# A two-layer graph attention kernel: the adjacency transposed on VectorE in 32x32 blocks of 4-byte words, and layer 1's sums combined on VectorE instead of GpSimd

## The chip, the cores and the metric

The kernel runs on one core of one Trainium2 chip. The metric is the device time of one execution in microseconds (us). Engines are named as in the profile: PE is TensorE, DVE is VectorE, ACT is ScalarE, POOL is GpSimd, SP is SyncE. A queue with a q behind its name (SPq, POOLq) is that engine's instruction queue, where DMAs are issued and semaphores waited for.

## The reference

The input is a matrix x of 8192 nodes by 128 features and a sparse 0/1 adjacency of 8192 by 8192 int32 (268 MB). Two attention layers follow each other, each as `x = x + layer(relu(layernorm(x)), adj, ...)`:

```
# layer 0: 2 heads of 64
s1, s2 = per-node, per-head scores from h @ W1.T, h @ W2.T
e   = leaky_relu(s1[i] + s2[j], 0.2), masked where adj[i, j] != 1
att = softmax over j;  out[i] = sum_j att[i, j] * (h @ W3.T + b3)[j]
# layer 1: 8 heads of 16
h_heads = (h @ W_w.T + W_b); scores = leaky_relu(s_src[i] + s_dst[j] + a_b, 0.2), masked where adj[i, j] == 0
out = elu(softmax(scores) @ h_heads + h)
```

The kernel never forms a softmax matrix. Since exp(leaky_relu(s1 + s2)) is a product of a factor of i and a factor of j, with one pair of factors where s1 + s2 > 0 and another where it is < 0, it needs only 0/1 masks (adjacency AND sign of s1 + s2), multiplied on PE with the values of node j that carry the factor of j, and afterwards scales the sums by the factors Ai and Ci of node i. The values are cut into three bf16 parts (`PARTS`), so that the products keep f32 precision. A mask is fp8, and it is the stationary operand (the weights) of the matmul.

## The kernel before, in words

There are four stages, with a barrier of all engines (`phase_over`) between the first three and their successors.

**Prologue of layer 0** (`pro_sync`, `pro_pool`, `pro_dve`, `pro_act`, `pro_pe`). x is loaded in eight pieces, normalised, transposed on PE and multiplied with the weights. Then the values `V32` of each pair of 128-node blocks (32 groups `g`) are multiplied with their factors on POOL (lines 389 to 391: two tensor_tensor of 256 elements and one small copy), and DVE and ACT cut them into the three parts (`cut` and `parts`; DVE lines 444 and 448, ACT lines 524 and 527). POOL runs ahead by up to six groups. Behind its products POOL issues the first four adjacency DMAs (`early0_pool`), then drains for the barrier.

**Main part of layer 0** (`main0_*`). The 8192 nodes i are cut into 16 chunks of 512, and the nodes j of each chunk into 16 groups of 4 blocks of 128. For each group ACT makes 6 of 8 sign masks (`side0`, line 669) and DVE 2 (`compare0`, line 723); DVE ANDs them with the transposed adjacency (`keep_minus0`, line 740) and XORs to get the other side (`make_plus0`, line 745); PE runs 64 matmuls of 195 columns (line 789). Four mask slots (`SLOTS`) lie between DVE and PE: `masks_free0` lets DVE and ACT run that far ahead. Per chunk the adjacency comes in 4 pieces of 4 groups: POOL loads them from DRAM by software DMA, which casts int32 to fp8 (`load0`, line 658), two buffers deep; SP transposes them as pairs of bytes with DMA transposes (`piece`, line 805), four for each piece, and stores the transposed bytes to `adjT8` for layer 1. At the end of a chunk ACT and DVE copy the eight PSUM banks to `stage0` (line 687), and POOL combines the chunk before in four calls of `norm` (lines 862 to 877), which stand on its queue between the loads: load 0, load 1, norm 0, load 2, norm 1, load 3, norm 2, norm 3. PE's sixteen chunks are one hardware loop (`pe.Fori`).

**Prologue of layer 1.** The same functions again. First DVE normalises the last chunk of layer 0 (`norm_last`), ACT stores it, and only SP's eighth load of x1 waits for that store (`x1_last`).

**Main part of layer 1** (`main1_*`). Four spans of 2048 nodes i; each has eight sweeps, one for each head, over 16 groups of 4 blocks j. In a group ACT makes 2 or 3 sign masks of 2048 elements (`side1_act`, line 939; 38 in a sweep), DVE the other 1 or 2 (`compare1`, line 957; 26 in a sweep), DVE ANDs the group's masks with the adjacency (`keep1`, line 970), and PE runs 8 matmuls of 408 columns and 64 of 102 columns (lines 1061 and 1068). In groups 0 and 1 of the next sweep DVE takes the sums out of PSUM (`take_sums`, line 986); then POOL combines them with Ai and Ci in eight instructions (`sweep`, lines 1133 to 1140), and after eight sweeps DVE normalises (`normalise1`, lines 1000 to 1008, in group 6 of the next span). The masks lie in memory as pairs: the four blocks of a group are two pairs, and the byte of a column n stands at 2n of its pair, so one mask instruction writes every second byte and PE reads weights with a step of 2 bytes.

**Last phase** (`fin_*`). Eight pieces are loaded, finished with elu and the residual on DVE and ACT, and stored by SP, one DMA for each.

## Time and profile before

| | |
|---|---|
| median of 3 runs | 4238.77 us (4227.17 to 4380.54) |
| profiled execution, its own time | 4234.09 us |
| its span, first to last instruction | 4232.4 us |
| mean granted TensorE clock | 0.958 |
| PE busy / DVE / ACT / POOL | 90% / 84% / 81% / 31% of the span |
| HBM read | 871.76 MB |

The span is the time from the first to the last instruction; the execution's own time lies 1.7 us above it. Busy shares are averages over stages with different limits. In time: the first prologue ends at about 165 us, layer 0's matmuls run from 178.6 to 1667 us, the second prologue reaches to 1820 us, the sweeps of layer 1 to about 4170 us, and the rest is the last phase. An instruction's mean duration overlaps with the start of the next one by about 0.08 us on DVE, so a sum of durations is a little more than the busy time. Matmul ends are modelled, so PE's time per matmul is best read from windows.

### The profile page before, as it was taken

Reading aid. Unit: us, or ns where it says so; the run is one execution under the profiler, and the core shown is the slowest. Engines: PE = TensorE matmul, PEld = TensorE weight load, DVE = VectorE, ACT = ScalarE, POOL = GpSimd, SP = SyncE. Lnnn points to the kernel's source line nnn. Section 1 sums busy time; section 2 is a strip of 40 time slices with the busy share of each in tenths; the row PEclk is TensorE's granted clock in tenths of the full one; section 3 lists DMA queues with packets and bytes.
Section 4 is the critical chain, followed back from the end, with each engine's and each line's share of the span. In section 5 each row is a group of like instructions: output and inputs, shape, how many; then the busy total and the mean of one; then the engine's idle time right before and its main releaser. Section 6 shows DMA issues by size and latency. Waiting matters only on the chain.

```text
span 4232.4 us, 128357 instructions
## 1 busy us (share of the span) xinstructions
PE 3790.2 (90%) x53730; PEld 3369.2 (80%) x53730; DVE 3553.4 (84%) x3055; ACT 3443.6 (81%) x3105; POOL 1304.8 (31%) x1322
## 2 busy tenths in 40 slices
PE   4399999999999997469999999999899999999994
PEld 3399999999999997357878778787788887787883
DVE  7566565666666566889999999999999999999998
ACT  4466666666666664589999999999899999999994
POOL 6334334444434343612121211212121221212120
PEclk8699999999999998789999999999999999999997
DMA  1699998899999885257777777777677777777776
GB/s 45 85 146 155 143 160 147 138 142 156 156 143 145 149 146 123 77 178 245 248 253 248 243 242 253 247 248 254 220 258 247 254 246 234 250 248 252 247 244 225
DMA packets 613400, 829.57 MB, mean 196 GB/s; under 512 B 285166, under 2 KB 294128, under 8 KB 600112
## 3 DMA queue, kind: packets, MB, share of 16 engines
q1 hardware_dynamic: 569528, 733.56, 57.2%
q0 software_dynamic: 37728, 78.39, 17.4%
q10 hardware_dynamic: 5538, 8.85, 0.9%
q8 instruction: 464, 7.60, 0.7%
q14 instruction: 142, 1.16, 0.1%
HBM read 871.76 MB, written 83.17 MB: 226 GB/s over the span
## 4 chain that ended last, share of the span: by engine, by line
PE 73%; DVE 13%; issue 6%; ACT 3%; DMA 2%; POOL 2%; SPq 1%; POOLq 1%; DVEq 0%; ACTq 0%
PE bank L789 31%; PE bank L1068 28%; PE bank L1061 12%; DVE work L970 4%; DVE work L957 3%; ACT work L939 2%; POOL work L389 1%; SPq L805 1%; DVE work L444 1%; PE bank L578 1%; POOLq L204 1%; DVE Xt L448 1%; DMA work<-in_adj 1%; DMA work<-adjT 1%; DVE work L986 1%
## 5 line engine op out<-in xcount | busy, mean ns | idle before, releaser
L939 ACT ACTIVATE work<-work,s_all 128x2048 int8<-128x2048 f32 x1216 | 2304.2, 1994 | 41.4 <-PE bank L1068 35.6
L1068 PEld LDWEIGHTS bank<-Xt,work 128*128 128x128 fp8e4 x32768 | 1533.5, 97 | 198.1 <-issue 131.1
L1068 PE MATMUL bank<-Xt,work 128*128 128x102 bf16 x32768 | 1571.2, 208 | 87.3 <-DVE work L970 83.6
L789 PE MATMUL bank<-Xt,work 128*128 128x195 bf16 x16384 | 1436.0, 249 | 119.5 <-DVE work L745 70.4
L789 PEld LDWEIGHTS bank<-Xt,work 128*128 128x128 fp8e4 x16384 | 1424.6, 98 | 130.9 <-issue 123.8
L669 ACT ACTIVATE work<-work,s_all 128x512 int8<-128x512 f32 x1536 | 967.5, 713 | 423.5 <-PE bank L789 377.0
L970 DVE TENSOR_TENSOR work<-work 128x2048 int32<-128x2048 int32 x512 | 1210.9, 2365 | 6.2 <-ACT work L939 6.2
L957 DVE TENSOR_SCALAR work<-work,s_all 128x2048 fp8e4<-128x2048 f32 x832 | 1076.0, 1324 | 9.5 <-DMA work<-s_rows 5.0
L1061 PE MATMUL bank<-Xt,work 128*128 128x408 bf16 x4096 | 831.0, 344 | 50.7 <-PEq L1045 36.8
L740 DVE TENSOR_TENSOR work<-work 128x1024 int32<-128x1024 int32 x256 | 339.1, 1324 | 499.5 <-DMA work<-work 261.0
L1061 PEld LDWEIGHTS bank<-Xt,work 128*128 128x128 fp8e4 x4096 | 367.7, 96 | 317.4 <-issue 55.5
L1133 POOL TENSOR_TENSOR x_in<-x_in,Ai 128x272 f32<-128x272 f32 x32 | 48.7, 1522 | 1801.4 <-DVE work L986 1801.4
L745 DVE TENSOR_TENSOR work<-work 128x1024 int32<-128x1024 int32 x256 | 326.9, 1277 | 0.1
L723 DVE TENSOR_SCALAR work<-work,s_all 128x512 fp8e4<-128x512 f32 x512 | 272.5, 574 | 54.3 <-PE bank L789 27.8
L862 POOL TENSOR_TENSOR work<-work,Ai 128x390 f32<-128x390 f32 x60 | 51.9, 865 | 490.7 <-ACT work L687 487.4
L658 POOL DMA_DIRECT2D work<-in_adj x128 | 94.4, 740 | 247.4 <-DMA work<-work 175.8
L389 POOL TENSOR_TENSOR work<-work 128x256 f32<-128x256 f32 x128 | 109.0, 871 | 62.4 <-ACT work L514 42.3
L687 ACT COPY work<-bank 128x390 f32<-128x390 f32 x64 | 26.3, 498 | 107.3 <-PE bank L789 107.3
L578 PE MATMUL bank<-wcat,work 128*128 128x132 f32 (+1 forms) x256 | 44.2, 348 | 65.7 <-DVE work L454 65.6
L578 PEld LDWEIGHTS bank<-wcat,work 128*128 128x128 f32 x256 | 42.9, 253 | 66.9 <-DVE work L454 66.9
L1135 POOL TENSOR_TENSOR work<-work,Ai 128x272 f32<-128x272 f32 x32 | 84.9, 2653 | 0.0
L864 POOL TENSOR_TENSOR w<-work 128x390 f32<-128x390 f32 x60 | 73.6, 1226 | 10.7 <-POOL work L863 10.7
(109 smaller groups left out, 1578.7 us busy)
## 6 DMA issues: line engine op xcount, KB each, us to landing
work<-adjT SPq DMA_DIRECT2D x512, 1024.0 KB, 5.3
work<-in_adj POOLq DMA_DIRECT2D x128, 512.0 KB, 13.2
adjT<-work SPq DMA_DIRECT2D x64, 1024.0 KB, 5.3
work<-s_rows SPq DMA_DIRECT2D x32, 1024.0 KB, 7.9
work<-s_rows ACTq DMA_DIRECT2D x16, 512.0 KB, 6.7
work<-x_dram SPq DMA_DIRECT2D x16, 512.0 KB, 6.7
work<-in_x SPq DMA_DIRECT2D x8, 512.0 KB, 9.8
work<-work SPq DMA_TRANSPOSE x256, 4.8
```

Source lines behind the costliest of these rows:

```text
L389: pool.tensor_tensor(o[:, :, :, t, 0:HD], Vv.rearrange("p b (h d) -> p b h d", h=H), bc(bexp[:, bl, 0:H, t], HD), ALU.mult)
L578: last = nc.tensor.matmul(bank[t % 4][:, b * p.VW:(b + 1) * p.VW], hT[:, (2 * t + b) * P:(2 * t + b + 1) * P], wcat[p.l][:, 0:p.VW], start ...
L669: last = nc.scalar.activation(mminus[k % SLOTS][:, h, j // PAIR, :, j % PAIR].bitcast(i8), s1bc0[slot][:, h, :], ACT.Sign, bias=s2_all[:, ...
L723: last = nc.vector.tensor_scalar(mminus[k % SLOTS][:, h, j // PAIR, :, j % PAIR], s1bc0[slot][:, h, :], s2_all[:, k * GJ0 + j, h:h + 1], 0 ...
L740: nc.vector.tensor_tensor(m, m, adj_words0(k), ALU.bitwise_and).then_inc(minus_ready0, 1)
L745: nc.vector.tensor_tensor(words0(mplus[k % SLOTS]), words0(mminus[k % SLOTS]), adj_words0(k), ALU.bitwise_xor).then_inc(plus_ready0, 1)
L789: last = nc.tensor.matmul(bank[n][:, t * PARTS * K0:(t + 1) * PARTS * K0], m[k % SLOTS][:, h, j // PAIR, i * P:(i + 1) * P, j % PAIR], X0[ ...
L939: last = nc.scalar.activation(mask8[k % SLOTS][:, :, j // PAIR, :, j % PAIR].bitcast(i8), s1, ACT.Sign, bias=s2_all[:, k * GJ1 + j, h:h + 1])
L957: last = nc.vector.tensor_scalar(mask8[k % SLOTS][:, :, j // PAIR, :, j % PAIR], s1, s2_all[:, k * GJ1 + j, h:h + 1], 0.0, ALU.add, ALU.is ...
L970: nc.vector.tensor_tensor(m, m, words1(adj8[k % SLOTS]), ALU.bitwise_and).then_inc(mask_ready, 1)
L1061: last = nc.tensor.matmul(acc[:, 0:H1 * PARTS * K1].rearrange("p (h k) -> p h k", h=H1), adj8[k % SLOTS][:, i // IB, j // PAIR, i % IB * P ...
L1068: last = nc.tensor.matmul(acc[:, n * M1:(n + 1) * M1], mask8[k % SLOTS][:, i // IB, j // PAIR, i % IB * P:(i % IB + 1) * P, j % PAIR], X1[ ...
```

## The change

The four blocks of a group now lie together as quads: one 4-byte word holds the bytes of four neighbouring nodes j for one column. DVE transposes the words in blocks of 32x32 (`transpose0`, one instruction of 512 words for each group, three groups ahead), and SP's DMA transposes are gone; the nodes are renumbered to fit, so the adjacency is loaded in bands of 32 partitions (four software DMAs for each piece with rows of 512 int32, where there were two with rows of 2048), the blocks of a chunk are every 16th block, and x, x1, the aggregate and the output are moved with other strides (x in 32 DMAs of 128 KB on SP and ACT where SP had 8 of 512 KB, the output in 4 stores a piece instead of 1, the rows s1 in 4 instead of 1). In the second prologue now all loads of x1 but the first wait for `x1_last`. Mask instructions write every fourth byte, and PE reads weights with a step of 4 bytes. PE's sixteen chunks of layer 0 are written out one after the other instead of a hardware loop; DVE's loop over pairs of chunks starts one pair later. In both prologues the products of POOL go to DVE, two groups ahead of the cut. In layer 1 the eight instructions of POOL's `sweep` go to DVE as `add_sums`, in three steps behind groups 2, 3 and 4, and the two memsets of a span with them; POOL only issues the store of the aggregate.

The core of the diff:

```diff
-PAIR = 2
+QUAD = 4
+SQ = 32
...
-        nat = [r.take(bf16, IB, JP0 * P // PAIR) for _ in range(S0)]
-        adjT = [r.take(bf16, JP0 // PAIR, CH) for _ in range(S0)]
-        mminus = [r.take(fp8, H0, GJ0 // PAIR, CH, PAIR) for _ in range(SLOTS)]
-        mplus = [r.take(fp8, H0, GJ0 // PAIR, CH, PAIR) for _ in range(SLOTS)]
+        nat = [r.take(fp8, CH // SQ, JP0 * SQ) for _ in range(S0)]
+        adjT = [r.take(fp8, JP0 // QUAD, CH, QUAD) for _ in range(S0)]
+        mminus = [r.take(fp8, H0, GJ0 // QUAD, CH, QUAD) for _ in range(SLOTS)]
+        mplus = [r.take(fp8, H0, GJ0 // QUAD, CH, QUAD) for _ in range(SLOTS)]
...
-        adj8 = [r.take(fp8, WIDE, GJ1 // PAIR, CH, PAIR) for _ in range(SLOTS)]
-        mask8 = [r.take(fp8, WIDE, GJ1 // PAIR, CH, PAIR) for _ in range(SLOTS)]
+        adj8 = [r.take(fp8, WIDE, GJ1 // QUAD, CH, QUAD) for _ in range(SLOTS)]
+        mask8 = [r.take(fp8, WIDE, GJ1 // QUAD, CH, QUAD) for _ in range(SLOTS)]
...
-                if p.l == 1 and g == LG - 1:
+                if p.l == 1 and g == 1:
...
 
+            def product(g):
+
+                if g >= XS:
+                    dve.wait_ge(p.s["lo_done"], g - XS + 1)
+                bl = slice(g * XG, (g + 1) * XG)
+                o = xf_view(p, g).rearrange("p (b h t) k -> p b h t k", h=H, t=2)
+                Vv, _, _ = p.views(g * XG, (g + 1) * XG)
+                for t in range(2):
+                    nc.vector.tensor_tensor(o[:, :, :, t, 0:HD], Vv.rearrange("p b (h d) -> p b h d", h=H),
+                                            bc(bexp[:, bl, 0:H, t], HD), ALU.mult)
+                nc.vector.tensor_copy(o[:, :, :, :, HD], bexp[:, bl, 0:H, :]).then_inc(p.s["xf_ready"], 1)
+
             def cut(q):
 
+                dve.wait_ge(p.s["b_exp"], 2 * (q + 1))
+                for g in range(q * GQ, q * GQ + 2):
+                    product(g)
                 for g in range(q * GQ, (q + 1) * GQ + (q == 3)):
+                    if g + 2 < (q + 1) * GQ:
+                        product(g + 2)
                     if g < 4 * GQ:
                         o, xs = xf_view(p, g), xparts(p, g)
...
-        adj_v = adj.rearrange("(c b p t) (q j) -> c q p b t j", b=IB // PAIR, p=P, t=PAIR, j=JP0 * P)
-        xchunk = x.rearrange("(c b p t) d -> c p b (t d)", b=IB // PAIR, p=P, t=PAIR)
-        x1chunk = x1_dram.rearrange("p (c i) d -> c p i d", i=IB)
...
         def load0(c, q):
 
             s = q % S0
-            for b in range(HALVES):
-                pool.dma_start(nat[s][:, b * PAIR:(b + 1) * PAIR, :].bitcast(fp8), adj_v[c, q, :, b]).then_inc(nat_in[s], 16)
+            for g in range(PG):
+                pool.dma_start(nat[s][band(g), :, :], adj_v[c // QUAD, c % QUAD, g, q]).then_inc(nat_in[s], 16)
 
...
+        def transpose0(c, k):
+
+            s = k // QP % S0
+            first = isinstance(c, int) and c == 0 and k < QP * S0
+            if k % QP == 0:
+                wait_alone(dve, nat_in[s], at(c, 16 * PG * NP0 // S0, 16 * PG * (k // QP // S0 + 1)))
+                if not first:
+                    wait_alone(dve, adj_stored[s], at(c, 16 * NP0 // S0, 16 * (k // QP // S0)))
+            if not first:
+                wait_alone(dve, plus_ready0, at(c, NG0, k + 1 - QP * S0))
+            m = nat[s].rearrange("p m j -> p (m j)").bitcast(i32).rearrange("p (g i c s) -> p g i c s", g=PG, i=IB, s=SQ)
+            o = quad0(k).rearrange("p (i g r) -> p g i r", i=IB, g=PG)
+            nc.vector.transpose(o, m[:, :, :, k % QP, :]).then_inc(transposed, 1)
...
+            for k in range(LEAD):
+                transpose0(0, k)
...
+                if k + LEAD < NG0:
+                    transpose0(c, k + LEAD)
+                elif following:
+                    transpose0(following[0], k + LEAD - NG0)
...
-            pair_loops0(dve, chunk)
+            chunk(0, 0, 0, (1, 0, 1))
+            chunk(1, 0, 1, (2, 1, 0))
+            with dve.Fori(1, NCH // 2 - 1) as pair:
+                chunk(pair * 2, pair, 0, (pair * 2 + 1, pair, 1))
+                chunk(pair * 2 + 1, pair, 1, (pair * 2 + 2, pair + 1, 0))
+            chunk(NCH - 2, NCH // 2 - 1, 0, (NCH - 1, NCH // 2 - 1, 1))
+            chunk(NCH - 1, NCH // 2 - 1, 1, None)
+
+        LEAD = 3
...
-            with pe.Fori(0, NCH) as c:
+            for c in range(NCH):
...
-                for i in range(IB):
-                    sync.dma_start_transpose(adjT[s][:, :, i * P:(i + 1) * P], nat[s][:, i, :]).then_inc(transposed[s], 16)
...
-                wait_alone(sync, transposed[s], at(c, 64 * NP0 // S0, 64 * (q // S0 + 1)))
-                sync.dma_start(adjT8[c, :, q * JP0 // PAIR:(q + 1) * JP0 // PAIR, :].rearrange("p j n -> p (j n)"),
...
+                wait_alone(sync, transposed, at(c, NG0, (q + 1) * QP))
+                sync.dma_start(adjT8[c, :, q * JP0 // QUAD:(q + 1) * JP0 // QUAD, :].rearrange("p j n -> p (j n)"),
+                               adjT[s].rearrange("p j n t -> p (j n t)").bitcast(u8)).then_inc(adj_stored[s], 16)
...
+            if step > 0:
+                wait_alone(dve, agg_step, at(c, 3 * H1, 3 * h + step))
+            first = PER_SWEEP * h
+            pair = bass.ds(c * WIDE + first // WIDE * NCH + first % WIDE, PER_SWEEP)
+            own = slice(first, first + PER_SWEEP)
+
+            def rows(v):
+                v = v[:, :, h].rearrange("p (i c a) -> p c i a", i=IB, a=WIDE)[:, bass.ds(c, 1)]
+                return bc(v.rearrange("p c i a -> p (c i) a"), K1)
+
+            def sect(n):
+                return stageM[:, :, n, :].rearrange("p (i a) k -> p i a k", a=WIDE)
+
+            if step == 0:
+                wait_alone(dve, bank_free, at(c, H1 * SUMS, (h + 1) * SUMS + 8))
+                if h == 0:
+                    if not (isinstance(c, int) and c == 0):
+                        wait_alone(dve, agg_stored, at(c, 16, 0))
+                    nc.vector.memset(acc_den, 0.0)
+                    nc.vector.memset(acc_num, 0.0)
+                nc.vector.tensor_tensor(stageA, stageA, bc(Ai[:, pair, :], K1), ALU.mult)
+                nc.vector.tensor_tensor(sect(0), sect(0), rows(Ci), ALU.mult)
+                chain(nc.vector.tensor_tensor(sect(1), sect(1), rows(Ai), ALU.mult))
+            elif step == 1:
+                nc.vector.tensor_tensor(acc_num[:, own, :, :], acc_num[:, own, :, :], stageA[:, :, :, 0:HD1], ALU.add)
+                nc.vector.tensor_tensor(acc_den[:, own, :], acc_den[:, own, :], stageA[:, :, :, HD1], ALU.add)
+                chain(nc.vector.tensor_tensor(stageM[:, :, 0, :], stageM[:, :, 0, :], stageM[:, :, 1, :], ALU.subtract))
+            else:
+                nc.vector.tensor_tensor(acc_num[:, :, h, :], acc_num[:, :, h, :], stageM[:, :, 0, 0:HD1], ALU.add)
+                chain(nc.vector.tensor_tensor(acc_den[:, :, h], acc_den[:, :, h], stageM[:, :, 0, HD1], ALU.add))
...
+                        if 2 <= k < 5 and h > 0:
+                            add_sums(c, h - 1, k - 2)
+                        elif 2 <= k < 5 and before is not None:
+                            add_sums(before, H1 - 1, k - 2)
...
-                pool.tensor_tensor(stageA, stageA, bc(Ai[:, pair, :], K1), ALU.mult)
-                pool.tensor_tensor(stageM[:, :, 0, :], stageM[:, :, 0, :], bc(Ci[:, rows, h], K1), ALU.mult)
...
-                pool.tensor_tensor(acc_num[:, :, h, :], acc_num[:, :, h, :], stageM[:, :, 0, 0:HD1], ALU.add)
-                chain(pool.tensor_tensor(acc_den[:, :, h], acc_den[:, :, h], stageM[:, :, 0, HD1], ALU.add))
...
-                pool.memset(acc_den, 0.0)
-                pool.memset(acc_num, 0.0).then_inc(agg_step, 1)
```

## Rows read from the trace of the kernel before

**Rows 1.** Page, costliest groups: line, engine, operation; busy us, mean ns, idle before.
```profile
L789 PE MATMUL bank<-Xt,work 128*128 128x195 bf16 x16384 | 1436.0, 249 | 119.5 <-DVE work L745 70.4
...
L578 PEld LDWEIGHTS bank<-wcat,work 128*128 128x128 f32 x256 | 42.9, 253 | 66.9 <-DVE work L454 66.9
```

**Rows 2.** Windows: one chunk of layer 0, and the sum over all sixteen chunks.
```profile
364.70:456.40 91.70, 88.58 (x1025) 87.94 (x1026) 59.67 (x68) 64.46 (x105) 41.86 (x55) 1.00 0.93 148
...
sum 1488.40, PE 1435.97 PEld 1424.55 DVE 924.04 ACT 983.46 POOL 623.01; mean PE 89.75 PEld 89.03 DVE 57.75 ACT 61.47 POOL 38.94
```

**Rows 3.** Waits, whole span: who waited for whom, us in total, times, longest.
```profile
PE bank L789 <- issue: 49.1, 15, 4.2
```

**Rows 4.** Timeline, one chunk boundary of layer 0: start, us, engine, line, idle before.
```profile
272.41 9.76 PE L789 MATMUL bank<-Xt,work 128*128 128x195 bf16 x97 [3.48 <-issue]
...
268.57 1.98 DVE L687 COPY work<-bank 128x390 f32<-128x390 f32 x4 [2.97 <-PE bank L789]
...
267.86 1.65 ACT L687 COPY work<-bank 128x390 f32<-128x390 f32 x4 [6.02 <-PE bank L789]
```

**Rows 5.** Timeline of POOL behind that boundary, two of its rows.
```profile
269.70 0.82 POOL L862 TENSOR_TENSOR work<-work,Ai 128x390 f32<-128x390 f32 x1 [32.09 <-ACT work L687]
...
280.02 1.53 POOL L658 DMA_DIRECT2D work<-in_adj  x2 [0.69 <-POOL x_in L877]
```

**Rows 6.** Page, DMA queues, and DMA issues with us to landing.
```profile
q0 software_dynamic: 37728, 78.39, 17.4%
...
work<-in_adj POOLq DMA_DIRECT2D x128, 512.0 KB, 13.2
```

**Rows 7.** End of the first prologue: a chain step, POOL and DVE timelines, line 444's group.
```profile
137.07 27.64 POOLq L204
...
142.05 3.11 POOL L658 DMA_DIRECT2D work<-in_adj  x4
...
143.43 1.48 DVE L448 TENSOR_TENSOR Xt<-work,Xt 128x520 bf16<-128x520 f32 x2
...
L444 DVE TENSOR_TENSOR work<-work,Xt 128x520 f32<-128x520 f32 (+1 forms) x64 | 59.5, 932 | 14.3 <-ACT Xt L524 13.7
```

**Rows 8.** Second prologue: two chain steps, then SP's loads of x1.
```profile
1744.10 2.09 DVE work L444 x2
...
1820.21 4.66 DMA work<-s_rows
...
1668.73 12.87 SPq L344 DMA_DIRECT2D work<-x_dram  x8
```

**Rows 9.** Windows: all of layer 1's sweeps, and one sweep of 72 us.
```profile
1825.00:4165.00 2340.00, 2239.58 (x36692) 1865.68 (x36693) 2324.51 (x1565) 2304.21 (x1216) 467.41 (x257) 0.99 0.75 245
...
2133.10:2205.10 72.00, 69.81 (x1153) 58.10 (x1154) 72.00 (x49) 72.00 (x39) 14.79 (x9) 1.00 0.76 250
```

**Rows 10.** DVE timeline in layer 1: the first row beside POOL's work, two without.
```profile
2062.48 2.78 DVE L970 TENSOR_TENSOR work<-work 128x2048 int32<-128x2048 int32 x1
...
2073.10 2.28 DVE L970 TENSOR_TENSOR work<-work 128x2048 int32<-128x2048 int32 x1
...
2075.30 1.28 DVE L957 TENSOR_SCALAR work<-work,s_all 128x2048 fp8e4<-128x2048 f32 x1
```

**Rows 11.** Groups by form, DVE in layer 1.
```profile
L970 DVE TENSOR_TENSOR work<-work 128x2048 int32<-128x2048 int32 x512 | 1210.9, 2365 | 6.2 <-ACT work L939 6.2
...
L957 DVE TENSOR_SCALAR work<-work,s_all 128x2048 fp8e4<-128x2048 f32 x832 | 1076.0, 1324 | 9.5 <-DMA work<-s_rows 5.0 <-issue 4.3
...
L1006 DVE TENSOR_TENSOR work<-work 128x512 f32<-128x512 f32 x12 | 8.3, 692 | 1.8
...
L1008 DVE TENSOR_TENSOR work<-work,w 128x2048 f32<-128x2048 f32 x3 | 6.9, 2292 | 0.4
```

**Rows 12.** Last combination on POOL, DVE idle beside it; a store of the last phase.
```profile
4176.24 0.68 POOL L1134 TENSOR_TENSOR work<-work,Ci 128x272 f32<-128x272 f32 x1
...
4189.52 0.39 SPq L1187 DMA_DIRECT2D out<-work  x1
```

More of the change, by code:

```diff
@@ L476, in pro_act @@
             if p.l == 0:
+                for g in range(2):
+                    x_load(act, p, g, (2, 3))
                 load_weights(act, 0)
+                for g in range(2, LG):
+                    x_load(act, p, g, (2, 3))
             def squares(g):
@@ L839, in load, with x_chunk @@
                 if not (first and q < S0):
-                    wait_alone(pool, transposed[s], at(c, 64 * NP0 // S0, 64 * (q // S0)))
+                    wait_alone(pool, transposed, at(c, NG0, (q - S0 + 1) * QP))
                 load0(c, q)
+            def x_chunk(c):
+                for g in range(PG):
+                    pool.dma_start(x_in[band(g), :, :], xchunk[c // QUAD, c % QUAD, g]).then_inc(x_chunk_in, 16)
             def norm(c, i):
@@ L938, in side1_act @@
             for j in range(on_act(k)):
[L939 removed]
+                last = nc.scalar.activation(mask8[k % SLOTS][:, :, j // QUAD, :, j % QUAD].bitcast(i8), s1, ACT.Sign,
                                             bias=s2_all[:, k * GJ1 + j, h:h + 1])
@@ L1038, in main1_dve @@
             take_sums(NR - 1, H1 - 1, range(SUMS))
+            for step in range(3):
+                add_sums(NR - 1, H1 - 1, step)
         NORM_AT = 6
@@ L1143, in span @@
-            def span(c, last):
-                pool.memset(acc_den, 0.0)
-                pool.memset(acc_num, 0.0).then_inc(agg_step, 1)
-                wait_alone(pool, agg_step, at(c, 3 * H1 + 1, 1))
-                for h in range(H1):
-                    sweep(c, h)
-                pool.sem_inc(agg_summed, 1)
-                if not last:
-                    wait_alone(pool, agg_ready, at(c, 1, 1))
-                    pool.dma_start(agg_dram[:, bass.ds(c * IW, IW), :],
-                                   acc_num.rearrange("p i h d -> p i (h d)")).then_inc(agg_stored, 16)
-                    wait_alone(pool, agg_stored, at(c, 16, 16))
@@ L1171, in gat_kernel, with pieces, part @@
         KEPT = NF - IW // FB
+        def pieces(t):
+            return slice(t * FB % IW // WIDE, (t * FB % IW + FB) // WIDE)
+        def part(src, t):
+            return spread(src)[t * FB // IW, :, pieces(t), :]
         def fin_sync():
```

153 lines of the change are left out of this document (60 added, 93 removed).

## The prediction

> **What bounds the kernel now.** I read the profile by stage: the page's groups, then windows per chunk, then the waits and timelines at the edges.
>
> In layer 0 the bound is PE. Line 789 runs 16,384 matmuls [rows 1]; a chunk of 1,024 keeps PE busy 88.6 of 91.7 us, and over sixteen chunks PE is busy 1,436 of 1,488.4 us, while DVE has 57.8 us of work in a chunk and ACT 61.5 [rows 2]. A group of 64 matmuls takes 88.6/16 = 5.54 us. What PE loses lies at the chunk edges: 15 waits called "issue", 49.1 us together [rows 3], one for each turn of the hardware loop. The DMA transposes fill the DMA engines, but PE never waits for them inside a chunk; they cost time only before the first one.
>
> In layer 1 three engines are full at once: in a sweep of 72.0 us DVE and ACT have no idle time and PE 2.2 us; over all sweeps DVE is busy 2,324.5 of 2,340 us, ACT 2,304.2 [rows 9]. DVE has the least room. It is slowed beside POOL: the AND takes 2.78 us there and 2.28 us alone, and alone the next instruction starts 2.20 us after it [rows 10].
>
> The first prologue ends with POOL: a 27.6 us stretch of its queue until 164.7 us, in which the early loads, issued at 142.05 us, land; DVE had finished at 144.9 us [rows 7]. The second one ends with DVE and its cut, from 1744.1 to 1820.2 us [rows 8].
>
> **The change, part by part.** The sum is made against the profiled execution, 4234.1 us (span 4232.4), which is 4.7 us below the median of the runs.
>
> *Chunk edges of layer 0.* PE's loop is written out, so I take the "issue" away: 49.1/15 = 3.27 us each. What is late next is the copy of the banks: PE ended at 272.41 - 3.48 = 268.93 us, DVE's four copies at 270.55 us [rows 4], and PE wants the last bank seven steps of 0.17 us behind its start, at 270.1 us. So 0.45 us stays: 15 x 2.8 = 42 us gained. Behind an edge the granted clock is often below 1.00: a chunk has 89.75 us of PE work on average, one at 1.00 has 88.58 [rows 2]. That is 16 x 1.17 = 19 us at most, nothing at least; I take 13. Together **-55 us**.
>
> *Transposes.* DVE gets one instruction of 512 words for each group. The nearest rows are tensor_tensor: 512 elements 692 ns, 2,048 elements 2,292 ns [rows 11], so 0.158 us + 1.042 ns an element, less 0.08 us of overlap: 0.61 us. Bounds: nothing, and twice that if blocks fill and drain in turn. That makes 58 + 10 = 68 us (at most 77) in a chunk of 88.6: hidden behind PE at either end. SP's 256 DMA transposes and their waits go, hidden before too; at the start of layer 0 they cost about 1 us over the masks, which I leave out. The store of a piece has the same bytes and rows.
>
> *Loads of pieces.* POOL issues four DMAs for each piece at about 0.76 us instead of two [rows 5], 6 us more in a chunk of POOL's 39 busy [rows 2]; x for `norm` costs 2 us more. Queued behind them are the `norm` calls, which nothing but `stage0` waits for. The packets become four times as many. One takes now 17.4% x 16 x 4232 us / 37,728 = 312 ns for 8 KB read [rows 6]. With a quarter of the bytes it takes between 78 and 312 ns, and a piece, 128 packets for each of 16 engines, between 10 and 40 us. I take 13 us, near the lower end: both early pieces together needed 22.7 us from their first issue to the barrier [rows 7], 11.3 each, so bytes set the pace there. The deadline is tight: `norm` 0 holds the load of piece 2 until 280.02, 11.1 us behind PE's end [rows 5]; the transposition of group 8 stands in DVE's queue ahead of group 6, whose masks PE wants at 6 x 5.54 = 33.2 us and which take DVE 4 us. So the piece may take 18 us. At 13 it costs nothing.
>
> While the AND and the compare run, POOL's DMA instructions take their usual 0.76 us each [rows 5]. The Trainium skill, "SBUF — State Buffer" (SBUF: two separate sides), speaks against this part: a two-port DVE instruction keeps GpSimd from writing the descriptors of its DMAs, 0.62 us alone becoming 3.1 us. By it 16 DMAs in a chunk would hold POOL 40 us longer and the piece would be late (the second rival).
>
> *Prologues.* DVE gets 32 x (2 x 0.345 + 0.11) = 25.6 us of products in each (256 elements by the same formula; the copy by its fixed part). It loses the slowdown by POOL: line 444 takes 932 ns for 520 elements and more, 0.71 us by the formula, and line 448 is alike, so 64 x 0.22 = 14 us for each prologue; and half of line 444's 14.3 us of waiting [rows 7]. Net +5 to +12 us for DVE; I take 6 for the second prologue. The first: DVE ends at about 151 us, and the loads, no longer behind the products, are issued some 20 us earlier (about 118 to 125 us) and land by 154. The barrier moves from 164.7 to 154: **-11 us**. The second has no early POOL load to hide it: **+6 us**. There the x1 loads behind the first wait for `x1_last`; SP's last load, the one that waits now, was issued by 1681.6 us [rows 8], after which a load must land where DVE had all of them: **+3 us** (0 to 6).
>
> *Layer 1.* POOL's work beside DVE goes. The ANDs fall from 2,365 to 2,280 ns and the compares from 1,324 to 1,280 [rows 10, 11]: 512 x 0.085 + 832 x 0.044 = 80 us off DVE. The eight instructions come: four of 272 elements at 0.361, two of 256 at 0.345, two of 16 at 0.095, 2.32 us; with 0.25 us for register work and three waits whose increments lie a group back, 2.6 us. Their upper bound is POOL's own pace alone, 0.68 us for 272 elements [rows 12], about 4.5 us. 32 x 2.6 = 83 us. Two memsets in each of four spans lie between the pace of the compare and of the AND, 1.2 and 2.2 us for the large one; I take the slow end, 10 us in all. DVE's sum: -80 + 83 + 10 = **+13 us**, of which I give back 3, because ACT's 38 masks (71.96 us a sweep) and not DVE alone make the 72.0. So **+10 us** (-10 to +75). Behind the steps on DVE stand the compares and ANDs of groups 3 to 5, the groups that POOL slowed before.
>
> *Last phase.* 24 stores more, 0.39 us each to issue [rows 12]; they count where SP loads behind a store and behind the last one: **+3 us**.
>
> PE's weights at a step of 4 bytes and masks written at that step I cost at nothing (third rival).
>
> Sum: -55 - 11 + 6 + 3 + 10 + 3 = **-44 us**, 4190 us.
>
> **Rivals.**
> 1. *The edge is not the loop's.* The gap at 272.41 stays, since a straight stream must be fetched too. Against it: the loop's body has no such wait, only its turn [rows 3]. 4190 + 42 = 4232 us.
> 2. *The pieces come late (slower).* DVE stands at the transposition of group 8, four masks ahead of PE at most. Price: 15 times what a piece takes over 18 us. Above 21 us the kernel is slower than before, above 27 us by more than 2%; with 25 us it is 4190 + 15 x 7 = 4295. For it: 312 ns a packet need only fall to 164. Against it: 11.3 us a piece at the start.
> 3. *Weights with a 4-byte step load slower.* PE has 72.0 - 69.8 us of room in a sweep over 1,024 matmuls of 102 columns, 2 ns each; each ns more costs 33 us. No row has fp8 at this step; the nearest are f32 weights, 253 ns each [rows 1]. Their passes differ, so they bound it from far. With 5 ns: 4190 + 3 x 33 = 4290. The Trainium skill (same page, Door 1: The DMA port swizzle) says a crossing into a new 16-byte line costs, unless two or more accesses hit a line; by that rule four hits in a line are free, and this rival falls. No row here shows it.
> 4. *Layer 1 falls to ACT's floor.* If the combination costs DVE under 1.5 us a sweep, main1 nears ACT's 2,304 us: 4190 - 35 = 4155.
>
> **How the numbers follow.** The forecast holds with 0.52 (its own range 4160 to 4225), rival 1 with 0.12, rival 2 with 0.17, rival 3 with 0.07, rival 4 with 0.12. The range runs from rival 4 to the milder half of rival 2: 4150 to 4260. A measurement of this kernel tells about 2% from no change, 85 us: below 4154 or above 4324. Faster needs rival 4 and a little more, 0.09; slower is the harder half of rival 2 and most of rival 3, 0.12; within, 0.79.
>
> **What would show it.** Layer 0: PE windows of 88.6 to 89.2 us a chunk, the waits of line 789 for "issue" gone; a wait of DVE's transposition for the piece while PE idles would be rival 2. A transposition of 0.6 to 0.7 us. The first barrier near 154 us, the second prologue 9 us longer. Layer 1: ANDs at 2.28 us throughout, eight DVE instructions of 2.6 us a sweep, sweeps of 72.0 us. PE above 2.95 us for 64 matmuls of 102 columns would be rival 3. The forecast is wrong if layer 0's sixteen chunks take over 1,460 us or layer 1's sweeps over 2,370.

## The result, and the profile after

The changed kernel takes **4823.3 us**, median of 4 runs (4821.82 to 4824.96); the kernel before, run beside it, 4234.4 (4227.17 to 4380.54). The ratio is 1.140, with an interval of 1.1375 to 1.142. It is slower by 14%, where I had forecast 4190 us and a range of 4150 to 4260. The 4380.54 us is an execution in the chip's slower state, and the ratio leaves it out.

The page's groups of the changed kernel, with the columns of [rows 1]. Its lines for the kernel before's 939, 957 and 970 are 971, 989 and 1002.

```profile
L971 ACT ACTIVATE work<-work,s_all 128x2048 int8<-128x2048 f32 x1216 | 3006.6, 2680 | 5.8 <-DMA work<-s_rows 5.8
L1140 PE MATMUL bank<-Xt,work 128*128 128x102 bf16 x32768 | 1728.8, 218 | 549.0 <-DVE work L1002 525.0 <-DVE x_in L1016 18.9 <-issue 4.0
...
L834 PE MATMUL bank<-Xt,work 128*128 128x195 bf16 x16384 | 1423.8, 248 | 53.3 <-DVE work L776 49.4
...
L989 DVE TENSOR_SCALAR work<-work,s_all 128x2048 fp8e4<-128x2048 f32 x832 | 1190.4, 1479 | 7.0 <-DMA work<-s_rows 5.1 <-issue 2.0
L1002 DVE TENSOR_TENSOR work<-work 128x2048 int32<-128x2048 int32 x512 | 1174.3, 2293 | 502.5 <-ACT work L971 497.8 <-DVE work L989 4.1
L687 ACT ACTIVATE work<-work,s_all 128x512 int8<-128x512 f32 x1536 | 1131.2, 857 | 191.5 <-PE bank L834 185.2 <-DMA work<-s_rows 6.0
...
L763 DVE STREAM_TRANSPOSE work<-work 128x512 int32<-128x512 int32 x256 | 179.3, 701 | 168.7 <-DMA work<-in_adj 168.3 <-DVEq L205 0.4
L676 POOL DMA_DIRECT2D work<-in_adj x256 | 171.8, 682 | 247.7 <-DVE work L763 140.8 <-PE bank L597 63.7 <-POOL x_in L908 21.2
```

The first row is the result. ACT makes the same 1,216 sign masks of layer 1 and is busy 3,006.6 us with them instead of 2,304.2 [rows 9], 2.47 us each instead of 1.89. It has no idle time left; DVE waits for it 497.8 us and PE for DVE 525.0. The masks of layer 0 have the same step and became slower as well, 857 ns each instead of 713 (1,131.2 us busy instead of 967.5).

Windows of the changed kernel: layer 0, layer 1's sweeps, and one chunk of layer 0 (columns as in [rows 2]: us, then busy time of PE, PE's weight loads, DVE, ACT and POOL with their counts, granted clock, DMA share, GB/s).

```profile
158.80:1590.00 1431.20, 1423.82 (x16384) 1410.64 (x16384) 1116.01 (x1335) 1147.33 (x1589) 759.17 (x987) 1.00 0.74 105
1748.00:4755.00 3007.00, 2445.08 (x36746) 2014.55 (x36747) 2496.00 (x1821) 3006.22 (x1216) 4.91 (x3) 0.93 0.59 191
...
338.00:427.00 89.00, 88.81 (x1027) 88.09 (x1025) 70.72 (x85) 72.15 (x101) 51.03 (x65) 1.00 0.76 108
```

The sweeps take 3007 us against 2340, and here ACT is busy for all of them and DVE, PE and POOL are not. Layer 0, in contrast, is 57 us shorter than before [rows 2]: chunks of 89.0 us, of which PE is busy 88.8, at a clock of 1.00. ACT has 72.2 us of work in such a chunk, so the slower masks stay hidden behind PE there; in layer 1 nothing hides them.

Three steps of the changed kernel's chain of waits (start us, us, what) place the difference.

```profile
145.63 4.91 DMA work<-s_rows
...
158.85 90.21 PE bank L834 x1024
...
1743.76 4.75 DMA work<-s_rows
```

PE's first matmul of layer 0 starts at 158.85 us instead of 178.6: -19.7. From there to the load of the second prologue's rows pass 1584.9 us instead of 1641.6 (from 178.6 to 1820.21 [rows 8]): -56.7. From there to the end pass 3079.5 us instead of 2412.2: +667.3. The sum is +590.9 us, which is the difference of the two spans (4823.3 and 4232.4).

### The profile page after: what moved, and what is told of

Its sections match the earlier page's. It is cut to its first block, busy times and chain, and to the rows that moved or that the text cites. A ratio compares the mean times of both kernels' runs of the same rounds, so it can differ in the third digit from the quotient of the medians.

```text
span 4823.3 us, 128409 instructions
## 1 busy us (share of the span) xinstructions
PE 3978.4 (82%) x53730; PEld 3499.4 (73%) x53730; DVE 3932.1 (82%) x3767; ACT 4310.3 (89%) x3105; POOL 837.2 (17%) x1042
## 3 DMA queue, kind: packets, MB, share of 16 engines
q0 software_dynamic: 139232, 78.40, 18.2%
## 4 chain that ended last, share of the span: by engine, by line
ACT 49%; PE 26%; issue 15%; DVE 6%; DMA 2%; POOL 2%; SPq 0%; ACTq 0%; DVEq 0%; POOLq 0%
ACT work L971 48%; PE bank L834 25%; DMA work<-in_adj 1%; DVE work L444 1%; DVE Xt L463 1%; DVE work L459 1%; PE bank L597 1%; ACTq L200 0%; DVE work L705 0%; PE bank L577 0%; DVE work L771 0%; POOL work L676 0%; DMA work<-x_dram 0%; DVE work L412 0%; DVE work L469 0%
## 5 line engine op out<-in xcount | busy, mean ns | idle before, releaser
L971 ACT ACTIVATE work<-work,s_all 128x2048 int8<-128x2048 f32 x1216 | 3006.6, 2680 | 5.8 <-DMA work<-s_rows 5.8
L1140 PEld LDWEIGHTS bank<-Xt,work 128*128 128x128 fp8e4 x32768 | 1674.4, 104 | 716.0 <-issue 689.9
L1140 PE MATMUL bank<-Xt,work 128*128 128x102 bf16 x32768 | 1728.8, 218 | 549.0 <-DVE work L1002 525.0
L1002 DVE TENSOR_TENSOR work<-work 128x2048 int32<-128x2048 int32 x512 | 1174.3, 2293 | 502.5 <-ACT work L971 497.8
L834 PE MATMUL bank<-Xt,work 128*128 128x195 bf16 x16384 | 1423.8, 248 | 53.3 <-DVE work L776 49.4
L834 PEld LDWEIGHTS bank<-Xt,work 128*128 128x128 fp8e4 x16384 | 1410.6, 98 | 66.5 <-issue 64.5
L687 ACT ACTIVATE work<-work,s_all 128x512 int8<-128x512 f32 x1536 | 1131.2, 857 | 191.5 <-PE bank L834 185.2
L989 DVE TENSOR_SCALAR work<-work,s_all 128x2048 fp8e4<-128x2048 f32 x832 | 1190.4, 1479 | 7.0 <-DMA work<-s_rows 5.1
L1133 PEld LDWEIGHTS bank<-Xt,work 128*128 128x128 fp8e4 x4096 | 374.3, 98 | 316.1 <-issue 58.4
L771 DVE TENSOR_TENSOR work<-work 128x1024 int32<-128x1024 int32 x256 | 328.1, 1282 | 126.2 <-ACT work L687 121.7
L741 DVE TENSOR_SCALAR work<-work,s_all 128x512 fp8e4<-128x512 f32 x512 | 319.1, 677 | 3.1 <-DMA work<-s_rows 3.1
L763 DVE STREAM_TRANSPOSE work<-work 128x512 int32<-128x512 int32 x256 | 179.3, 701 | 168.7 <-DMA work<-in_adj 168.3
L676 POOL DMA_DIRECT2D work<-in_adj x256 | 171.8, 682 | 247.7 <-DVE work L763 140.8
L895 POOL TENSOR_TENSOR w<-work 128x390 f32<-128x390 f32 x60 | 77.3, 1288 | 10.7 <-POOL work L894 10.7
L546 ACT CAST Xt<-work 128x520 bf16<-128x520 f32 (+1 forms) x64 | 41.9, 655 | 35.8 <-DVE work L459 35.4
## 6 DMA issues: line engine op xcount, KB each, us to landing
work<-in_adj POOLq DMA_DIRECT2D x256, 256.0 KB, 10.8
```

The costliest lines, as they stand in the source:

```text
L676: pool.dma_start(nat[s][band(g), :, :], adj_v[c // QUAD, c % QUAD, g, q]).then_inc(nat_in[s], 16)
L687: last = nc.scalar.activation(mminus[k % SLOTS][:, h, j // QUAD, :, j % QUAD].bitcast(i8), s1bc0[slot][:, h, :], ACT.Sign, bias=s2_all[:, ...
L741: last = nc.vector.tensor_scalar(mminus[k % SLOTS][:, h, j // QUAD, :, j % QUAD], s1bc0[slot][:, h, :], s2_all[:, k * GJ0 + j, h:h + 1], 0 ...
L763: nc.vector.transpose(o, m[:, :, :, k % QP, :]).then_inc(transposed, 1)
L771: nc.vector.tensor_tensor(m, m, adj_words0(k), ALU.bitwise_and).then_inc(minus_ready0, 1)
L834: last = nc.tensor.matmul(bank[n][:, t * PARTS * K0:(t + 1) * PARTS * K0], m[k % SLOTS][:, h, j // QUAD, i * P:(i + 1) * P, j % QUAD], X0[ ...
```

## The experiments

Twelve kernels ran on the chip, in four sets; "before" is each time the kernel before, run beside them (medians from 4234 to 4243 us). Below, "run 2" is the kernel of experiment 2, and so on.

**1. What a write with a step costs, by itself.** Behind the last phase of the kernel before, ACT and then DVE make masks of 128x2048, eight of each kind, alone on the chip's core and one after the other, and write them at different steps (the distance from one written element to the next):

```diff
+        def stepped(dest, step, n=2048):
+            v = dest[:, 0:n * step]
+            return v.rearrange("p (a n t) -> p a n t", a=WIDE, t=step)[:, :, :, 0]
...
+            for _ in range(8):
+                alone_scalar(nc.scalar.activation(stepped(dest8, 4).bitcast(i8), s1, ACT.Sign, bias=b))
```

> The kernel before, with a quiet stage behind its last phase: ACT alone makes 8 sign masks of 2048 elements in each of ten forms, then DVE alone 8 compares in each of five, every one waiting for the one before; the forms differ in the element size and in the step of the output only. Their durations are read, not the time of the kernel. Theory A (the price lies in ACT's own write: single bytes with a step of 4 bytes): int8 at steps 1 and 2 takes 1.99 us, at step 4 2.4 us or more although nothing else runs, and f32 at its step of 4 bytes 1.99 us. Rival B (PE's weight reads or DVE's writes collide with ACT's writes only while they run): all ten forms take 1.99 us. Rival C (the price is of the distance, so that it grows with the lines touched): 2-byte and 4-byte elements at the same distances are as slow as bytes, and steps 8 and 16 slower still.

The groups of that stage (line, engine, operation, out<-in; busy us, mean ns). The lines stand for: int8 at a step of 16, 8 and 4 bytes (1274, 1272, 1270); bf16 at every second element, 4 bytes (1278); int8 at 3 (1268); f32 at every second element, 8 bytes (1282); int8 at 2 and 1 (1266, 1264); f32 without a gap, 4 bytes (1280). On DVE fp8 at 8, 4 and 1 bytes (1294, 1292, 1288).

```profile
L1274 ACT ACTIVATE work<-work,s_all 128x2048 int8<-128x2048 f32 x8 | 74.8, 9353 | 0.3
L1272 ACT ACTIVATE work<-work,s_all 128x2048 int8<-128x2048 f32 x8 | 38.7, 4833 | 0.3
L1270 ACT ACTIVATE work<-work,s_all 128x2048 int8<-128x2048 f32 x8 | 20.5, 2557 | 0.3
L1278 ACT ACTIVATE work<-work,s_all 128x2048 bf16<-128x2048 f32 x8 | 20.5, 2557 | 0.3
L1294 DVE TENSOR_SCALAR work<-work,s_all 128x2048 fp8e4<-128x2048 f32 x8 | 20.0, 2498 | 0.3
L1268 ACT ACTIVATE work<-work,s_all 128x2048 int8<-128x2048 f32 x8 | 17.3, 2160 | 0.3
L1282 ACT ACTIVATE work<-work,s_all 128x2048 f32<-128x2048 f32 x8 | 17.0, 2126 | 0.3
L1266 ACT ACTIVATE work<-work,s_all 128x2048 int8<-128x2048 f32 x8 | 16.0, 2003 | 0.3
L1264 ACT ACTIVATE work<-work,s_all 128x2048 int8<-128x2048 f32 x8 | 16.0, 2001 | 7.0 <-SPq L204 6.8
...
L1280 ACT ACTIVATE work<-work,s_all 128x2048 f32<-128x2048 f32 x8 | 16.0, 2001 | 0.3
L1292 DVE TENSOR_SCALAR work<-work,s_all 128x2048 fp8e4<-128x2048 f32 x8 | 10.9, 1361 | 0.3
...
L1288 DVE TENSOR_SCALAR work<-work,s_all 128x2048 fp8e4<-128x2048 f32 x8 | 10.3, 1286 | 258.8 <-ACTq L204 258.6
```

Theory A holds, and rival B falls: ACT alone, with no other engine at work, needs 2.56 us for a mask at a step of 4 bytes and 2.00 at 1 or 2, +0.56 us, and the sweeps had +0.58 from start to start. So no collision with DVE or PE is needed. It isn't the 4 bytes as such: f32 without a gap moves on by 4 bytes an element and costs 2.00 us. Nor does every gap cost: int8 at a step of 2 leaves every second byte out and takes 2.00 us too. bf16 and int8 at 4 bytes take the same 2.56 us; at 8 bytes int8 takes 4.83 and f32 2.13. Rival C is right in that steps of 8 and 16 cost bytes more still, and wrong for f32. What in the engine makes this pattern the runs don't show. DVE has it too, but later: 6% at 4, 94% at 8.

**2 and 3. That write at a step of 2 in the changed kernel, and at a step of 4 in the kernel before.** In layer 1 alone, ACT and DVE write their masks at a step of 2 bytes in the changed kernel, and at 4 in the kernel before. Both kernels leave out that a mask must lie under the columns of its adjacency, so their layer 1 is not the reference's; the instructions are otherwise the same. The edit of the first:

```diff
+        def mask_bytes(k, j):
+            flat = mask8[k % SLOTS].rearrange("p a j n t -> p a (j n t)")
+            return flat.rearrange("p a (j n t) -> p a j n t", j=2, t=2)[:, :, j // 2, :, j % 2]
...
-                last = nc.scalar.activation(mask8[k % SLOTS][:, :, j // QUAD, :, j % QUAD].bitcast(i8), s1, ACT.Sign,
+                last = nc.scalar.activation(mask_bytes(k, j).bitcast(i8), s1, ACT.Sign,
```

> The changed kernel, but in layer 1 both ACT's signs and DVE's compares write every second byte instead of every fourth, while PE, the AND, the adjacency and all else stay as changed; the masks of layer 1 so stand under other columns than the adjacency, and layer 1's values are not the reference's. Theory A: ACT's mask falls from 2.47 to 1.89 us a start, a sweep from 93.6 to about 72 us, the kernel from 4823 to 4165 +- 15 us. Rival B, if the collision is with PE's reads at 4 bytes: it stays above 4700 us. Rival C, by the distance alone: as theory A.

> The kernel before, but in layer 1 both ACT's signs and DVE's compares write every fourth byte; PE still reads every second, so the masks stand under other columns and layer 1's values are not the reference's. Theory A: ACT's 38 masks of a sweep take 38 x 2.47 = 94 us and the kernel 4234 + 32 x (94 - 72) = 4930 us, 4880 to 4940. Rival B (PE's reads at 4 bytes are needed for the collision): 4234 us, or less than 4400.

Measured: **4156.4 us** for the changed kernel with a step of 2 (ratio to before 0.980, 0.9757 to 0.9841), and **4884.3 us** for the kernel before with a step of 4 (1.1515, 1.1465 to 1.1566). Two groups of the first and one of the second:

```profile
L975 ACT ACTIVATE work<-work,s_all 128x2048 int8<-128x2048 f32 x1216 | 2306.3, 1997 | 37.0 <-PE bank L1144 31.2 <-DMA work<-s_rows 5.8
L1144 PE MATMUL bank<-Xt,work 128*128 128x102 bf16 x32768 | 1573.9, 208 | 78.0 <-DVE work L1006 75.3 <-issue 1.0 <-DVE x_in L1020 0.8
...
L1006 DVE TENSOR_TENSOR work<-work 128x2048 int32<-128x2048 int32 x512 | 1167.5, 2280 | 9.9 <-ACT work L975 9.2 <-DVE work L993 0.7
```

```profile
L943 ACT ACTIVATE work<-work,s_all 128x2048 int8<-128x2048 f32 x1216 | 2990.6, 2783 | 6.4 <-DMA work<-s_rows 6.2 <-PE bank L1072 0.2
```

The write step alone accounts for the whole loss, in both directions: 667 us out of the one, 642 into the other. What is left of the change without it is a gain of 2%. PE still reads its weights at a step of 4 there, at 208 ns a matmul, as the kernel before does at a step of 2 (1571.2 us for the same 32,768 there, 1573.9 here): PE's reads cost nothing. DVE's compares are slower too in the changed kernel, 1,479 ns against 1,279 in run 2. That is 16%, where DVE alone had 6% in run 1; what adds the rest was not tested, and it does not set the time, since DVE waits for ACT.

**4. PE's chunks written out, alone, in the kernel before.**

```diff
-            with pe.Fori(0, NCH) as c:
+            for c in range(NCH):
```

> The kernel before with one edit: PE's sixteen chunks of layer 0 written out instead of the hardware loop. Theory: the 15 waits of 3.3 us called issue go and leave under 0.5 us each, and the clock stays at 1.00 behind an edge, so that layer 0 takes 1430 to 1440 us instead of 1488 and the kernel 4180 to 4190 us. Rival (in the changed kernel the edges closed because DVE or the DMA queues were otherwise loaded): 4225 us or more.

Measured: 4241.8 us, ratio 1.0006 (0.9988 to 1.0025). That is the rival's range, not mine: nothing is gained. Waits of that kernel (who for whom: us, times, longest):

```profile
DVE work L740 <- DMA work<-work: 369.8, 38, 22.2
POOL work L658 <- DMA work<-work: 309.5, 18, 29.9
...
PE bank L789 <- DVE work L745: 125.1, 21, 67.0
```

And steps of its chain of waits inside two chunks (start us, us, what):

```profile
368.96 13.25 DMA work<-in_adj
...
385.34 11.69 SPq L805
...
407.71 12.65 SPq L805
420.41 6.52 DMA work<-work
429.52 1.14 DVE work L745
430.80 22.20 PE bank L789 x256
```

The waits called "issue" are gone, and in their place stands the supply: the load of a piece, SP's DMA transposes on a DMA share of 0.92, DVE behind them, and then PE. Of PE's 125.1 us, 67.0 are the one wait for the prologue, which the kernel before has too; the other 20 waits take 58.1 us, where the kernel before has five of this kind, 3.3 us together, and the 49.1 of "issue". It looks as if the loop's turns had left just the time that the transposes wanted; that is my reading, and no run isolates it.

**5. The loop put back, with the transposition on DVE.** The kernel of run 2, with PE's chunks as a hardware loop again.

> The kernel of the run with step 2 in layer 1 (4156 us), with PE's sixteen chunks as a hardware loop again. It leaves the same thing wrong as that kernel: layer 1's masks lie under other bytes than the adjacency. Theory A (DVE's transposition frees layer 0 of the DMA transposes, and only then is the loop's turn on the path): 15 turns of 2.8 to 3.3 us come back, layer 0 from 1432 to 1474 to 1481 us, in all about 4200 us, and the waits of PE called issue are back (about 49 us). Rival B (the loop costs nothing here either, as it gained nothing in the kernel before; all of layer 0's gain is the transposition's): 4156 us, within 8.

Measured: 4201.7 us (ratio 0.9938, 0.9921 to 0.9954), as theory A has it. Within the one profile each, the rows of the second prologue are loaded at 1788.5 us against 1745.2 in run 2: the loop costs 43 us here. PE's waits for "issue" are back with 36.8 us in 15 times, and its busy time in layer 0 is 1,436 us at a clock of 0.98 instead of 1,424 at 1.00. So the gain of layer 0 comes of two parts that need each other: writing out the loop alone gives 0 (run 4), DVE's transposition with the loop kept some 14 of the 57 us.

**6. Layer 1's sums on DVE alone, in the kernel before** (the functions of the diff, with pairs in place of quads).

> The kernel before with one part alone: layer 1's eight instructions a sweep and two memsets a span on DVE in three steps, POOL none. My prediction's term was +10 us (-10 to +75). The step 2 run had layer 1's sweeps at 2342 us against 2340 before. Theory A: 4232 to 4250 us, ratio 0.998 to 1.003, the ANDs at 2.28 us and the compares at 1.28 throughout. Rival: taken alone it frees or costs more than 15 us, because the quad layout of the other run hid something.

Measured: 4232.9 us, ratio 1.000 (0.9986 to 1.0014). The window over its sweeps:

```profile
1829.00:4170.00 2341.00, 2246.51 (x36789) 1868.97 (x36790) 2321.23 (x1822) 2306.02 (x1216) 1.76 (x3) 0.99 0.74 245
```

2341 us against 2340 [rows 9], with DVE 2,321 us busy against 2,324.5. This part is neutral. That leaving POOL frees on DVE what the eight instructions take is not shown by this run: its ANDs take 2,371 ns, as before (2,365), and its compares 1,370 (1,324 before). In run 2 the ANDs take 2,280 and the compares 1,279, together 82 us less than before, where I had put 80. The two ran in different sets; ACT's masks too are recorded longer here (2,042 ns against 1,997) at the same busy time (2,306 us in both), so a longer mean need not be a slower pace. I can't say from these runs what makes the means differ.

**7. All that isn't the transposition.** The kernel before with PE written out, the products on DVE and layer 1's sums on DVE.

> The kernel before with three parts together: PE's chunks written out, the products of both prologues on DVE, layer 1's sums on DVE; the adjacency still transposed by DMA and the masks still in pairs. Theory A (layer 0's gain needs the transposition off the DMA engines): layer 0 within 10 us of before, first barrier about 15 us earlier, second prologue 0 to 6 us longer, layer 1 within 5 us: 4222 to 4240 us, ratio 0.996 to 1.000. Rival B (the parts help each other): 4200 us or less.

Measured: 4211.9 us, ratio 0.9949 (0.9932 to 0.9966), between the two theories. PE's first matmul starts at 155.0 us instead of 178.6, and from there to the rows of the second prologue pass 1644.3 us instead of 1641.6. So the whole gain is the first prologue, with the products off POOL; PE's written-out chunks and layer 1's sums give nothing measurable without the transposition.

**8. Fewer masks for ACT in the changed kernel**, 34 of 64 in a sweep instead of 38:

```diff
-SHARED = (2, 4, 7, 9, 12, 14)
+SHARED = (4, 12)
```

> The changed kernel with ACT making 34 of the 64 sign masks of a sweep of layer 1 instead of 38, DVE 30 instead of 26; nothing else. Theory A (ACT's step-4 masks at 2.47 us from start to start are the only bound of the sweeps): ACT 34 x 2.47 = 84 us a sweep, DVE 78 + 4 x 1.4 = 83.6, sweeps of 84 to 86 us instead of 93.6, layer 1 from 3007 to about 2700 to 2760 us, the kernel at 4520 us (4500 to 4580). Rival (ACT and DVE slow each other by writing at that step, so that more on DVE slows ACT's masks further): ACT's mask above 2.60 us from start to start and the kernel above 4620.

Measured: 4540.7 us (1.0709, 1.0683 to 1.0736), in theory A's range. ACT is busy 2,704.1 us for 1,088 masks, 2.485 each, where it was 2.473: its own pace hardly changes when DVE writes more at that step. The bound moves as ACT's count does. Of the 2,730 us of the sweeps DVE is now busy 2,635 and ACT 2,704. DVE's 2,635 is over 2,340 already and grows with each mask that it takes, so no split of the masks brings layer 1 back to 2340 us.

**9. Words of 2 bytes.** The changed kernel with transpositions of 2-byte words, so that the blocks lie as pairs again and every mask is written at a step of 2, in both layers:

```diff
-QUAD = 4
+QUAD = 2
...
+            for e in range(2):
+                o = adjT[s][:, k % QP * 2 + e, :, :].rearrange("p n t -> p (n t)").bitcast(i16)
+                last = nc.vector.transpose(o.rearrange("p (i g r) -> p g i r", i=IB, g=PG), m[:, :, :, k % QP * 2 + e, :])
+            last.then_inc(transposed, 1)
```

> The changed kernel with words of 2 bytes instead of 4: DVE transposes 32x32 blocks of 2-byte words, two instructions of 512 words for a group instead of one, so the four blocks lie as pairs again and every mask is written at a step of 2 bytes, in both layers; the output needs 8 stores a piece instead of 4. Theory A (ACT's writes of bytes at a step of 4 are all that made the change slow, and the layer 0 part needs only that DVE transposes, not how wide the words are): ACT's masks of 2048 back at 2.00 us, those of 512 at 0.71 us, DVE in layer 0 from 69.8 to about 80 us in a chunk of 89, still behind PE, layer 1's sweeps about 2342 us; together 4160 us (4150 to 4180), about 2% faster than the kernel before. Rival: a transposition of 2-byte words costs DVE over 1.1 us for 512 words, then DVE needs 69.8 + 16 x (2 x 1.1 - 0.7) = 94 us or more a chunk, layer 0 falls to DVE and the kernel is at 4240 or more.

Measured: 4211.9 us (0.9961, 0.9947 to 0.9975). That is 0.4% below the kernel before and far below the changed kernel, but 52 us short of theory A. Layer 1 is as expected (ACT 2,305.9 us). Layer 0 takes 1479 us, and the rival's reason doesn't hold either: a transposition of 512 2-byte words takes 687 ns. DVE has 75.5 us of work in a chunk and stands another 185.5/16 = 11.6 waiting for pieces. Of the same 139,232 packets one takes 23.9% x 16 x 4208.7 us / 139,232 = 116 ns here and 18.2% x 16 x 4823.3 / 139,232 = 101 ns in the changed kernel; the rows of a load lie 64 KB apart in DRAM here and 128 KB there. That the distance is the cause was not tested.

With one mask of a group moved from DVE to ACT (`DVE0 = ((3, 0),)`):

> The kernel with transpositions of 2-byte words, with one sign mask of a group of layer 0 on DVE instead of two (ACT makes seven of eight). In that kernel DVE had 75.5 us of work in a chunk of 91 and stood another 11.6 us (185.5/16) waiting for its pieces, PE lost 34 us to it at the edges. Theory A (DVE's work plus its wait for the pieces has taken the place of PE as layer 0's bound): DVE loses 16 x 0.5 = 8 us a chunk, ACT goes from 61 to 72, both stay behind PE, layer 0 falls from 1480 to about 1435 us and the kernel to 4165 us (4155 to 4180). Rival B (the pieces themselves come at the pace of the DMA queue, whatever DVE does): layer 0 stays within 10 us, 4205 to 4215.

Measured: 4209.0 us (0.9923, 0.9902 to 0.9944): rival B, DVE's load isn't what binds. The chain of waits of that kernel, around one edge:

```profile
578.50 2.77 DMA x_dram<-x_in
581.96 1.94 POOL work L680 x3
583.90 19.18 DMA work<-in_adj
607.68 11.18 PE bank L840 x128
```

POOL stands in its fourth `norm` and the store behind it, issues two pieces within 10 us of each other, and the one on the chain takes 19 us to land. With the fourth `norm` one load later in POOL's queue, with one and with two masks on DVE:

```diff
+                    if q == 0 and c > 1:
+                        norm(c - 2, IB - 1)
-                    for i in range(IB):
+                    for i in range(IB - 1):
```

> The kernel with transpositions of 2-byte words and one mask of a group on DVE, with POOL's queue in another order: the fourth norm of a chunk, with the store of x1 and the wait for it, stands one load later, behind the first load of the chunk after the next instead of ahead of it. In that kernel's chain POOL ends its third and fourth norm, waits for the store and issues the next piece at 581.96 us, the one after it at 589.07, and both are on the way at once and land after 18 to 19 us. Theory A (that place in POOL's queue makes the pieces late, and they hold layer 0 at 92 us a chunk): the first piece is issued 14 to 17 us earlier, chunks of 89 us, layer 0 at 1435 us instead of 1472, the kernel at 4170 us (4160 to 4182). Rival B (the packets, 116 ns each where the changed kernel had 101, set the pace, whatever the order): within 8 us of the 4209 before the edit.

> The same edit of POOL's queue with two masks of a group on DVE, as in the changed kernel. DVE has 75.5 us of work in a chunk of 89. Theory A: 4170 us too (4160 to 4190), since 13 us are left for its waits. Rival B: within 8 us of the 4212 without the edit.

Measured: **4198.9 us** (0.9911, 0.989 to 0.9931) and 4208.2 us (0.9935, 0.9914 to 0.9955). That is at most 10 us of the 39 that theory A wanted for the first, and rival B for the second. Even the 10 us are barely told from nothing: the ratios to the kernel before, 0.9923 and 0.9911, have intervals that overlap, and in the two profiles layer 0's matmuls take 1469 us instead of 1477. The chain of waits of the first again, a later edge:

```profile
621.06 1.49 POOL rec L910
623.40 1.25 POOL x_in L914
626.06 1.26 POOL work L680 x2
627.32 17.46 DMA work<-in_adj
648.11 1.22 DVE work L782
649.47 56.88 PE bank L840 x640
```

The late piece is now the one behind `norm` 0, and it holds PE at the seventh group. That is the second rival of the prediction, step by step, in a kernel in which such a load on the chain takes 16.5 to 18.4 us; in the changed kernel the four that stand on the chain take 14.6 to 15.6. What would bring its packets down to 101 ns stays open. This kernel has the lowest time here of those whose masks lie in the order that the adjacency has, though its interval overlaps with those of the same kernel without the edit (0.9902 to 0.9944) and of the one with two masks (0.9914 to 0.9955).

## Why the prediction was wrong

The step that failed is one sentence: "PE's weights at a step of 4 bytes and masks written at that step I cost at nothing (third rival)". The third rival then spoke of PE's reads alone. **The writes had neither a term, nor bounds, nor a rival**, though no row of the kernel before shows a byte written with a step over 2, and ACT had no room at all (72.00 of 72.0 us [rows 9]), so that each per cent on its masks was 23 us. The missing term is 1,216 x (2.47 - 1.89) = 705 us on ACT. Its idle time before the masks fell from 41.4 to 5.8 us, which took up 36 of them, and 667 were left on the path. Run 1 shows the price of one mask, and runs 2 and 3 that it is the whole loss.

The rule cited from the Trainium skill, "SBUF — State Buffer" (Door 1: The DMA port swizzle), says that two or more accesses in a 16-byte line run at full bandwidth, and names neither an engine nor reads or writes. For PE's reads the measurement agrees (run 2). For ACT's writes it does not: four bytes to a line cost 28% more, and two to a line 2.4 times as much (4833 ns). The measurement decides.

Point by point:
- *Chunk edges*: -55 forecast, -57 measured in the windows of layer 0. The sum was right, with 12 us of it the clock where I took 13. But "the DMA transposes fill the DMA engines, but PE never waits for them" was read too lightly, and I named the copy of the banks as the next thing to be late: it was the transposes (run 4), and only their going made the edges worth anything (run 5). Taken alone, writing out the loop was worth nothing.
- *Transpositions*: 0.61 us taken, 0.70 measured; hidden, with DVE 70.7 us of 89.
- *Pieces*: 13 us taken. The median of one DMA, a quarter of a piece, is 10.8 us from issue to landing, but they spread (5.0 to 21.5 in one chunk), and on the chain stand four of 14.6 to 15.6; a packet takes 101 ns, within the bounds of 78 and 312. Rival 2 all but stayed away in the changed kernel: PE waits for DVE 49.4 us in layer 0, and 47.1 of them are the wait for the prologue. At 17 to 19 us it came in the kernels of experiment 9, where 18 was named as the point.
- *POOL beside DVE*: its loads take 0.68 us each to issue, where they took 0.76 [rows 5]. The 3.1 us that the Trainium skill, "SBUF — State Buffer" (SBUF: two separate sides), gives for a GpSimd DMA beside a two-port copy of DVE do not show here, with 256 transpositions more on DVE. Whether any DVE instruction of this kernel is a two-port one no run shows.
- *First prologue*: -11 forecast, -19.7 measured at PE's start, the barrier at 145.6 us instead of 154: its chain now ends with DVE's cut and the rows s1, and no longer with POOL.
- *Second prologue*: +9 forecast. With layer 0's windows 57 us shorter and the stretch 56.7 shorter, it is about 0 to 2. The reading was wrong: it did not end "with DVE and its cut". On the chain of the kernel before stand POOL's products, from 1789.45 to 1817.2 us, and the change took them away too:

```profile
1789.45 2.11 POOL work L389 x2
1791.56 0.68 POOL work L391
...
1816.53 0.69 POOL work L391
```

- *Layer 1's sums*: +10 forecast; +1 alone (run 6). That the terms of -80 and +83 cancel fits the sum; by themselves they show in run 2 only, where the eight instructions have mean durations of 2.90 us together; the estimate was 2.32 without eight overlaps of 0.08.
- *Last phase*: +3 forecast; not told apart. Run 2 took 2.5 us less than before from its second prologue's rows to the end, all included.

Run 2 puts the rest of the sum to the test: without the missed term the change is at 4156 us, where the forecast had 4190. By its spans it is 77.5 us below the kernel before, where I had 44: 19.0 instead of 11 at PE's start, 56.0 instead of 46 from there through the second prologue, and 2.5 gained instead of 13 lost behind it. That rival 4 said 4155 is luck: its sweeps were to fall towards ACT's 2,304 us, and they take 2342.

## What to carry to other kernels

When a change moves bytes in memory, cost the layout once for every engine that touches it, writers and readers apart, and look first at the engine with no idle time. An operation that isn't in the trace at that step has unknown cost: give it bounds, or measure it alone (eight instructions of each kind settle it). And look at what supplies an engine before taking away one of its waits: here the DMA engines ran at 93%, PE's waits only changed their name (run 4), and the gain came when the supply was made lighter too.

## What the runs showed that I had not expected

- ACT writing 2,048 elements: int8 at steps of 1, 2, 3, 4, 8 and 16 bytes takes 2001, 2003, 2160, 2557, 4833 and 9353 ns; bf16 at 4 bytes 2557; f32 at 4 bytes 2001 and at 8 bytes 2126. DVE writing fp8: 1286 at 1, 1361 at 4, 2498 at 8.
- A 32x32 transposition on DVE of 512 elements takes 701 ns in words of 4 bytes and 687 ns in words of 2: for these two widths the time goes by the element, not by the byte.
- PE reading fp8 weights at a step of 4 bytes takes 208 ns a matmul of 102 columns, as at a step of 2.
- A memset of 2,048 f32 on DVE takes 1,765 ns, between the pace of the compare and of the AND, as estimated.
- Two instructions that hide behind PE in layer 0 got slower by the same change without a price: ACT's masks of 512 elements from 713 to 857 ns, DVE's compares from 574 to 677. With the step back at 2 (experiment 9) they take 718 and 593.
